# Semaphore raised by VectorE's own instructions instead of separate increments, in a four-layer graph kernel

**Profiler page.** How to read it: one execution, slowest core, us unless ns; L and a number is a source line. 1 busy time by engine, 2 the same in 40 slices (tenths; PEclk the granted TensorE clock), 3 DMA queues, 4 the chain that set the end, 5 groups by cost and what they waited for, 6 DMA issues and landing times.

```text
span 1962.5 us, 26182 instructions
## 1 busy us (share of the span) xinstructions
PE 1483.8 (76%) x8997; PEld 850.8 (43%) x8997; DVE 1497.1 (76%) x2539; ACT 804.7 (41%) x2292; POOL 1290.0 (66%) x1196
## 2 busy tenths in 40 slices
PE   3879588887878779797978789887978878792404
PEld 1545344444444545444444445445444544451202
DVE  1345887878797887879798888879798787969653
ACT  5454435353452535344353545354353535321101
POOL 2037776768767676767767676767767675776720
PEclk9888778777887888777788987786887878776655
DMA  4123433333342333333343333423243342112220
GB/s 134 54 55 80 66 78 59 88 59 66 47 84 60 67 78 59 88 24 90 57 67 78 64 84 60 88 24 90 57 67 78 58 89 24 28 26 29 26 17 5
DMA packets 106625, 120.25 MB, mean 61 GB/s; under 512 B 71486, under 2 KB 71614, under 8 KB 106430
## 3 DMA queue, kind: packets, MB, share of 16 engines
q0 software_dynamic: 36864, 37.82, 19.5%
q1 hardware_dynamic: 69566, 79.98, 13.0%
HBM read 109.27 MB, written 8.45 MB: 60 GB/s over the span
## 4 chain that ended last, share of the span: by engine, by line
DVE 49%; PE 26%; issue 10%; POOL 9%; ACT 3%; DMA 1%; DVEq 1%; POOLq 0%; SPq 0%; ACTq 0%
POOL slots L416 8%; PE ps_tr L657 8%; DVE slots L1071 7%; DVE slots L1070 6%; DVE lists L1267 5%; PE ps_tr L665 3%; PE ps_tr L646 3%; PE ps_misc L765 2%; PE ps_misc L836 2%; PE ps_prod L676 2%; DVE y_mid L1062 2%; DVE low L1063 2%; DVE slots L1110 2%; DVE merged L1071 1%; DVE stat_norm L1046 1%
## 5 line engine op out<-in xcount | busy, mean ns | idle before, releaser
L416 POOL DMA_INDIRECT slots<-h_rows,row_no x1152 | 1278.1, 1110 | 589.1 <-issue 345.5
L475 ACT ACTIVATE columns_t<-ps_tr 128x512 f32<-128x512 f32 (+1 forms) x160 | 93.5, 591 | 656.8 <-PE ps_tr L665 434.5
L657 PE MATMUL ps_tr<-adj_t,y_mid 128*128 128x512 bf16 x1024 | 302.4, 442 | 34.2 <-DVEq L1064 31.8
L1070 DVE TENSOR_TENSOR slots<-slots 128x512 f32<-128x512 f32 (+3 forms) x160 | 174.7, 1092 | 47.1 <-DMA slots<-h_rows,row_no 31.6
L657 PEld LDWEIGHTS ps_tr<-adj_t,y_mid 128*128 128x128 bf16 x1024 | 107.0, 112 | 202.3 <-issue 136.9
L1267 DVE MAX8 lists<-ps_key 128x8 f16<-128x1024 f32 x128 | 157.8, 1233 | 48.2 <-PE ps_key L746 32.5
L494 ACT ACTIVATE h<-x,stat_norm 128x64 f32<-128x64 f32 x384 | 128.0, 335 | 113.9 <-DVEq L1048 113.9
L1071 DVE TENSOR_TENSOR slots<-slots 128x512 f32<-128x512 f32 (+3 forms) x160 | 173.5, 1084 | 0.0
L630 PE MATMUL ps_tr<-ident_h,adj_n 128*128 128x128 f16 x1024 | 101.7, 263 | 80.0 <-ACT adj_t L475 39.9
L646 PE MATMUL ps_tr<-h_t,w_l_sb 65*128 65x512 f32 x192 | 155.7, 919 | 0.5 <-ACT h_t L475 0.5
L665 PE MATMUL ps_tr<-adj_t,low 128*64 128x512 bf16 x1024 | 149.4, 418 | 0.0
(11 more groups left out here) (210 smaller groups left out, 2578.9 us busy)
## 6 DMA issues: line engine op xcount, KB each, us to landing
adj_f<-in_adj SPq DMA_DIRECT2D x128, 512.0 KB, 4.6
slots<-h_rows,row_no POOLq DMA_INDIRECT x1152, 3.1
x<-in_x SPq DMA_DIRECT2D x16, 256.0 KB, 3.1
h_rows<-h SPq DMA_DIRECT2D x16, 256.0 KB, 2.9
out<-x SPq DMA_DIRECT2D x16, 256.0 KB, 2.6
xc<-in_L_gnn_W SPq DMA_DIRECT2D x1, 64.0 KB
w_sb<-in_L_gnn_W SPq DMA_DIRECT2D x2, 32.0 KB
h_rows<-zeros SPq DMA_DIRECT2D x2, 32.0 KB, 1.5
```

What stands on the lines that cost most here:

```text
L416: pool.indirect_dma_start(out=slots[:, slot_of(par, s), t * C:(t + 1) * C], out_offset=None, in_=table[par][:, :], in_offset=bass.Indirect ...
L475: act.activation(dst, view, ACT.Copy, scale=scale).then_inc(tr_free, 1)
L657: nc.tensor.matmul(dst[:, :], top_halves(pair_of)[:, j, :], adj_t[g % 3][:, columns[j]], start=(j == 0 and not begun), stop=False)
L1070: st.done(v.tensor_tensor(low_to, first, second, ALU.min))
```

**Timings so far.**

| what | value |
|---|---|
| measured time, median of 3 | 1961.05 us (1960.03 to 1966.52) |
| the profiled execution's own time | 1964.29 us |
| its span in the profile | 1962.5 us |
| VectorE busy | 1497.1 us (76%), 2539 instructions |
| TensorE busy | 1483.8 us (76%), 8997 instructions |
| GpSimd busy | 1290.0 us (66%), 1196 instructions |
| ScalarE busy | 804.7 us (41%), 2292 instructions |
| mean granted TensorE clock | 0.783 of full speed |

**Computes.**

```python
# --- layer 0 (adj_preln) ---
h = jnp.maximum(_layernorm(x, axis=-1), 0.0)
x = x + _L0_gnn_ref(h, adj, L0_gnn_kernel)      # relu(D^-1/2 (A+I) D^-1/2 h K)
# --- layer 1 (adj_preln) ---
h = jnp.maximum(_layernorm(x, axis=-1), 0.0)
x = x + _L1_gnn_ref(h, adj, L1_gnn_W, L1_gnn_b) # [h, Gh, GGh, GGGh] W^T + b
# --- layer 2 (adj_preln) ---
h = jnp.maximum(_layernorm(x, axis=-1), 0.0)
# neighbours dilated, weighted quantiles (0.25, 0.5, 0.75) over them, then an MLP
x = x + _L2_gnn_ref(h, adj, nodemask, L2_gnn_W1, L2_gnn_b1, L2_gnn_W2, L2_gnn_b2)
# --- layer 3 (adj_preln) ---
h = jnp.maximum(_layernorm(x, axis=-1), 0.0)
x = x + _L3_gnn_ref(h, adj, L3_gnn_weight, L3_gnn_bias)
return x
```

**Modification.** Wherever VectorE ran step(instruction) followed by sem_inc(semaphore), the instruction now raises that semaphore itself and no longer raises v_step. Where a later instruction of VectorE needs the result, VectorE waits for that same semaphore (key_read, product_read, agg and slot waits); elsewhere the wait is gone. In a full turn 45 such sem_inc instructions go. The semaphores flag_ready and result_ready, and the increment of misc_free in aggregate, repeated another one; their waiters use key_free, prod_free and agg_ready instead. Arithmetic, shapes and the order of the instructions stay as they were.

```diff
     MISC = numbered(turns, [("c", "spread"), ("c", "hid.0"), ("c", "hid.1"), ("c", "mlp")])
+    MISC_FREED = numbered(turns, [("c", "hid.0"), ("c", "hid.1"), ("c", "mlp")])
     PROD = numbered(turns, [("d", "lin3"), ("b", "lin0"), ("b", "lin1"), ("b", "v1"), ("b", "v2"), ("b", "v3")])
...
         rows_listed = sem("rows_listed")
-        flag_ready, over_ready = sem("flag_ready"), sem("over_ready")
+        over_ready = sem("over_ready")
         gathered = [[sem(f"gathered{i}_{k}") for k in range(2)] for i in range(2)]
...
         wide_summed = sem("wide_summed")
-        result_ready = sem("result_ready")
         out_done = sem("out_done")
...
             def store_result(g):
-                sp.wait_ge(result_ready, g + 1)
+                sp.wait_ge(prod_free, PROD["lin3", g] + 1)
                 settle(sp)
...
             def misc_turn(name, g):
-                at_least(pe, misc_free, MISC[name, g])
+                at_least(pe, misc_free, MISC_FREED[name, g])
...
             def spread_wide(g):
                 pe.wait_ge(wide_summed, g + 1)
-                misc_turn("spread", g)
+                misc_turn("hid.0", g)
                 for t in range(T):
...
             def hidden_rows(g, i):
+                if i == 0:
+                    pe.wait_ge(agg_ready, g + 1)
                 misc_turn(f"hid.{i}", g)
...
             def slow_pe(g):
-                pe.wait_ge(flag_ready, g + 1)
+                pe.wait_ge(key_free, KEY["over", g] + 1)
                 settle(pe)
...
             def slow_v(g):
-                dve.wait_ge(flag_ready, g + 1)
+                dve.wait_ge(key_free, KEY["over", g] + 1)
                 settle(dve)
...
             def norm_begin(name, g):
...
                 step(v.tensor_reduce(total, tiles(x[g % 4]), AX.X, ALU.add))
-                step(v.tensor_scalar(less_mean, total, -1.0 / C, None, ALU.mult))
-                dve.sem_inc(mean_ready, 1)
+                v.tensor_scalar(less_mean, total, -1.0 / C, None, ALU.mult).then_inc(mean_ready, 1)
...
                     step(v.tensor_tensor(rstd, rstd, scale_by, ALU.mult))
-                step(v.tensor_tensor(shift, less_mean, rstd, ALU.mult))
-                dve.sem_inc(rstd_ready, 1)
+                v.tensor_tensor(shift, less_mean, rstd, ALU.mult).then_inc(rstd_ready, 1)
...
             def split(value_and_rest, last):
...
                 step(v.tensor_tensor(rest, value, tops[:, :, 0:C], ALU.subtract))
-                step(v.tensor_tensor(last[:, :, 0:C], rest, tops[:, :, C:2 * C], ALU.subtract))
-                dve.sem_inc(parts_ready, 1)
+                v.tensor_tensor(last[:, :, 0:C], rest, tops[:, :, C:2 * C], ALU.subtract).then_inc(parts_ready, 1)
...
                 step(v.tensor_copy(parts_w[:, 1, :], agg_w[:, :]))
-                step(v.tensor_tensor(parts_w[:, 2, :], agg_w[:, :], parts_w[:, 1, :], ALU.subtract))
-                dve.sem_inc(wide_summed, 1)
+                v.tensor_tensor(parts_w[:, 2, :], agg_w[:, :], parts_w[:, 1, :], ALU.subtract).then_inc(wide_summed, 1)
...
                 step(v.tensor_tensor(three, three, last, ALU.add))
-                step(v.tensor_tensor(agg, agg, tiles(three), ALU.add))
-                dve.sem_inc(slots_read, 1)
-
-            def widest(to_16, values, left):
-
+                v.tensor_tensor(agg, agg, tiles(three), ALU.add).then_inc(slots_read, 1)
+
+            def widest(g, to_16, values, left):
+
+                key_read("compact", g)
                 step(v.max(out=to_16[:, 0:SLOTS], in_=values))
...
-            def free_key():
-                dve.sem_inc(key_free, 1)
+            def key_read(name, g):
+                dve.wait_ge(key_free, KEY[name, g] + 1)
...
             def degrees(g):
...
                 st.done(v.reciprocal(d0[par], root[:, :]))
-                step(v.tensor_scalar(s_root, root[:, :], 1e-7, None, ALU.add))
-                dve.sem_inc(wide_ready, 1)
+                v.tensor_scalar(s_root, root[:, :], 1e-7, None, ALU.add).then_inc(wide_ready, 1)
+                dve.wait_ge(wide_ready, g + 1)
                 st.done(v.tensor_reduce(wide_count[par][:, :], wide[par][:, :], AX.X, ALU.add))
...
             def select_wide(g):
-                step(v.tensor_tensor(place[:, :], read_key("place", g)[:, 0:T], wide[g % 2][:, :], ALU.mult))
-                free_key()
-                step(v.tensor_tensor(select[:, :, :], places[:, :].unsqueeze(1).to_broadcast([P, T, P]),
-                                     place[:, :].unsqueeze(2).to_broadcast([P, T, P]), ALU.is_equal))
-                dve.sem_inc(select_ready, 1)
+                v.tensor_tensor(place[:, :], read_key("place", g)[:, 0:T], wide[g % 2][:, :], ALU.mult)\
+                    .then_inc(key_free, 1)
+                key_read("place", g)
+                v.tensor_tensor(select[:, :, :], places[:, :].unsqueeze(1).to_broadcast([P, T, P]),
+                                place[:, :].unsqueeze(2).to_broadcast([P, T, P]), ALU.is_equal)\
+                    .then_inc(select_ready, 1)
...
             def wide_keys(g):
-                step(v.tensor_tensor(key_w[:, :], read_key("compact", g), key_row[:, :], ALU.mult))
-                free_key()
+                v.tensor_tensor(key_w[:, :], read_key("compact", g), key_row[:, :], ALU.mult).then_inc(key_free, 1)
...
                 step(v.tensor_scalar(dropped[:, :], key_row[:, :], key_1, None, ALU.is_equal))
-                step(v.scalar_tensor_tensor(dropped[:, :], key_row[:, :], key_2, dropped[:, :], ALU.is_equal, ALU.add))
-                dve.sem_inc(dropped_ready, 1)
+                v.scalar_tensor_tensor(dropped[:, :], key_row[:, :], key_2, dropped[:, :], ALU.is_equal, ALU.add)\
+                    .then_inc(dropped_ready, 1)
...
             def wide_pair(g):
...
                 step(v.tensor_scalar(pair[:, :], keys, key_1, None, ALU.is_equal))
-                step(v.scalar_tensor_tensor(pair[:, :], keys, key_2, pair[:, :], ALU.is_equal, ALU.add))
-                free_key()
-                step(v.tensor_scalar(key_own[:, :], ident_h[:, :], self_mask[:, 0:1], None, ALU.mult))
-                dve.sem_inc(pair_ready, 1)
+                v.scalar_tensor_tensor(pair[:, :], keys, key_2, pair[:, :], ALU.is_equal, ALU.add).then_inc(key_free, 1)
+                v.tensor_scalar(key_own[:, :], ident_h[:, :], self_mask[:, 0:1], None, ALU.mult).then_inc(pair_ready, 1)
...
             def wide_lists(g):
-                step(v.max(out=by_others, in_=read_key("cross", g)[:, 0:P]))
-                free_key()
+                v.max(out=by_others, in_=read_key("cross", g)[:, 0:P]).then_inc(key_free, 1)
+                key_read("cross", g)
                 st.done(v.tensor_scalar(crowd[:, :], by_others[:, SLOTS - 1:SLOTS], self_mask[:, 0:1], 1024.0, ALU.mult,
...
                                      lost.unsqueeze(1).to_broadcast([P, LIST, 2 + SLOTS]), ALU.is_equal))
-                step(v.tensor_tensor(over_b[:, :], crowd[:, :], over[:, :], ALU.add))
-                dve.sem_inc(over_ready, 1)
+                v.tensor_tensor(over_b[:, :], crowd[:, :], over[:, :], ALU.add).then_inc(over_ready, 1)
                 st.done(v.tensor_copy(lists[:, COLS * SLOTS:COLS * SLOTS + 1], self_mask[:, 0:1]))
...
             def flag_crowds(g):
-                step(v.tensor_scalar(flag[:, g % 3:g % 3 + 1], read_key("over", g)[:, 0:1], P + 0.5, None, ALU.is_gt))
-                free_key()
-                dve.sem_inc(flag_ready, 1)
+                v.tensor_scalar(flag[:, g % 3:g % 3 + 1], read_key("over", g)[:, 0:1], P + 0.5, None, ALU.is_gt)\
+                    .then_inc(key_free, 1)
...
             def row_list(g, t):
-                step(v.max(out=lists[:, t * SLOTS:(t + 1) * SLOTS], in_=read_key(f"row{t}", g)))
-                free_key()
+                v.max(out=lists[:, t * SLOTS:(t + 1) * SLOTS], in_=read_key(f"row{t}", g)).then_inc(key_free, 1)
...
             def row_numbers(g):
+                key_read(f"row{T - 1}", g)
                 step(v.tensor_scalar(row_no_f[:, :], lists[:, :], 0.0, -1.0, ALU.max, ALU.mult))
-                step(v.tensor_scalar(row_no[g % 2][:, :], row_no_f[:, :], float(N), None, ALU.add))
-                dve.sem_inc(rows_listed, 1)
+                v.tensor_scalar(row_no[g % 2][:, :], row_no_f[:, :], float(N), None, ALU.add).then_inc(rows_listed, 1)
...
+            def product_read(name, g):
+                dve.wait_ge(prod_free, PROD[name, g] + 1)
+
             def layer0_out(g):
                 dve.wait_ge(prod_full, PROD["lin0", g] + 1)
-                step(v.scalar_tensor_tensor(y, by_tile(ps_prod), 0.0, over_c(d0[g % 2]), ALU.max, ALU.mult))
-                dve.sem_inc(prod_free, 1)
+                v.scalar_tensor_tensor(y, by_tile(ps_prod), 0.0, over_c(d0[g % 2]), ALU.max, ALU.mult)\
+                    .then_inc(prod_free, 1)
+                product_read("lin0", g)
                 step(v.tensor_tensor(tiles(x[g % 4]), tiles(x[g % 4]), y, ALU.add))
...
```

(23 more changed lines are left out.)

**Predicted.** VectorE and TensorE were taken to bound the kernel by turns; 55 to 60% of some 6.8 us saved, 3.9 us per turn over 15.5 turns, gave 60 us less: 1901 us, range 1872 to 1930 us.

**After the run.** The kernel now needs 5.3% less time.

The changed kernel takes 1861.19 us (median of 4 runs, 1848.89 to 1863.87) beside 1963.78 us (1960.03 to 1971.14) before: a ratio of 0.9465, 95% interval 0.9419 to 0.9511, or 102.6 us less. The forecast was 1901 us with a range of 1872 to 1930 us. The direction was right, the size was not: 60 us were forecast.

The account below looks back on a forecast made before the run.

Parts of the forecast that it names:

- What the change saves on VectorE: Per full turn, 45 increments at 0.10 us (4.5 us) plus up to 0.12 us of overlap at about 35 places (4.2 us).
- How much reaches the end: Share of VectorE's saving that shortens the kernel: 55 to 60% of some 6.8 us, 3.9 us per turn over 15.5 turns.
- what VectorE saves there becomes waiting: In the row lists and MLP, TensorE has little pause, so VectorE's saving turns into waits for keys and products.
- TensorE's 26% of the chain: Part of the chain of the turn that ended last lying on TensorE, 26%, its share growing as VectorE gets faster.
- the rival named: TensorE, with fewer pauses, gets a clock below 0.783 and its chain part outgrows VectorE's saving: 1975 us; chance of slower 0.02.
- no limit yet: GpSimd's gathers with issue time take 101.5 us per turn, 9 us under the old turn and 5 us under the new.
- the turn that was forecast: A turn of about 106.6 us after the change, down from 110.5 us.

**Why the size was wrong and the direction right.**

**Main cause.** The 102.6 us (1963.78 to 1861.19 us) come in the main from VectorE's own instruction stream. Per turn it lost 45 separate increments and some 30 of its waits for its own instructions, 7.7 us of its own time, which is busy time and idle times of up to 0.16 us (101.5 to 93.8 us). Its longer waits came to 10.1 us per turn before and after, so the mean of ten middle turns fell by 7.7 us, from 111.6 to 103.9 us. (That is one profiled execution each, 1964.29 and 1848.89 us; the second is 12 us faster than the median, and by 102.6 in place of 115.4 us a typical turn saves some 6.8 us.) TensorE's granted clock in the last stretch of a turn is full in some turns and lower in others. Turns that are equal in this fell by 7.3 us at the lower clock (112.2 to 104.9 us, without the turns that wait for gathers) and by 8.5 us at full clock (106.2 us, one turn, to 97.7 us).

Two further comparisons have TensorE's pauses filled with 14 matmuls per turn, so that the last stretch has full clock in all ten turns on both sides. There the change alone took the time from 1878.18 to 1829.18 us, only 49 us, as VectorE then waits for gathered rows in every turn. With 8 of 72 gathers left out on the changed side as well, the turn went from 105.8 to 97.9 us, 7.9 us, and the time to 1757.77 us. That pair is not quite even: the gathers were left out on one side only (the other side waits 0.4 us at most for them in its middle turns), and the mean granted clock is 0.831 and 0.857.

**What the change saves on VectorE: right.** The prediction had 4.5 us for the increments and up to 4.2 us for the waits, 6.8 us likely. With the increments gone and all waits kept VectorE's own time fell by 3.8 us and the kernel took 1885.28 us; dropping the waits too brought 3.9 us more. Together 7.7 us, inside the 4.5 to 8.7 us. The price of an increment came out at 0.084 us instead of 0.10 us. In the kernel's time the first half was worth 76 us and the second 24 us: with all waits kept three of ten turns have full clock in the last stretch and no middle turn is held by the gathers; without these waits the gathers hold five of ten turns.

**How much reaches the end: the step that failed.** The prediction took 55 to 60% of the saving, 3.9 us per turn, and said of the rest that "what VectorE saves there becomes waiting", from TensorE's 26% of the chain. The term was mis-sized by nearly a factor of two: 7.7 us per turn arrived in the profiled execution, some 6.8 us in a typical one. No row gave this share either: 26% off leaves 74%, which is 5.0 us per turn or 78 us. The share of the chain on TensorE was read as a fixed floor. In the last 36 to 47 us of the turn, where the row lists and the MLP stand, VectorE's long waits for TensorE exist only at the lower granted clock. There the stretch went from 47.3 to 44.1 us and about 2 us became waiting; at full clock it went from 41.0 to 36.3 us and almost nothing did.

**The granted clock: the rival named had the wrong sign, and its opposite was missing.** The prediction let a busier TensorE be granted less than 0.783. The profiled execution of the changed kernel shows 0.812, its other runs 0.797 to 0.806. The last stretch had full clock in four of ten turns where it had it in one. The clock matters by itself: seven runs of the unchanged kernel lie between 1945.15 us (granted clock 0.797) and 1970.49 us (0.780), and with the old VectorE program and 14 matmuls per turn put into TensorE's pauses the granted clock rose to 0.831 and the time fell to 1878.18 us. In a lower-clock turn of the kernel before TensorE paused twice just ahead of the fall, 1.8 us for the wide sum and 2.2 us for the aggregate; the pauses ended at 951.9 and 957.6 us, and the clock was 1.00 until 959.6 us and 0.50 from 959.9 us on. In the changed kernel the pauses are 1.4 and 1.7 us. The Trainium skill, TensorE: Matmul & The Clock Gate, Part 1 (The HAM clock gate), says that "the default state is throttled, and activity releases the throttle"; the filled kernel agrees, 0.831 against 0.783.

The gain by the clock is smaller than it looks. In the profile those turns of the changed kernel that have no wait for gathers take 104.9 us with the lower clock in the last stretch (two turns) and 97.7 us with the full one (three turns). In the old mix of nine and one that makes 104.2 us, 7.4 us under the 111.6 us of before; in the new mix of six and four 102.0 us, 2.2 us more. This is an estimate from one execution.

**GpSimd: "no limit yet" held only for the turn that was forecast.** For a turn of 106.6 us it was right: with the increments gone and all waits kept the turn is 106.7 us and the middle turns are not held by gathers. But the gathers take 101.4 us per turn, and a turn of 97.7 us can't repeat: the next one or two wait for rows, 2.7 to 5.1 us. The measured mean of 103.9 us is 1.9 us over the 102.0 us worked out above, and VectorE's waits for rows come to 1.9 us per turn. So clock and gathers nearly cancel, 7.4 + 2.2 - 1.9 = 7.7 us; that the sum equals VectorE's own saving is chance. With full clock in the last stretch of all ten turns the changed kernel took 1829.18 us and waited for gathers in every one; with 8 gathers fewer 1757.77 us.

**What stays open.** Which turns get the full clock is not explained by the two pauses alone. In the kernel before the one turn with full clock has the same pauses, 1.8 and 2.2 us, as the turn before it without; with 45 increments added to the changed kernel they are 1.5 and 1.7 us and none of ten turns has full clock, with all waits kept 1.6 and 1.8 us and three have it, in the changed kernel 1.4 and 1.7 us and four have it. The pauses earlier in the turn differ as well, and no run separates them.

**What to carry to other kernels.**

Where one engine's queue paces a turn, let its instructions raise the semaphores themselves and wait only where data is reused: price the increment by the gap in the timeline and the wait by the overlap of a pair that has none between, and count both. A share of the chain on TensorE need not be a floor for the rest while its granted clock is below 1.00: compare the same stretch at both clocks before deciding how much of a saving will be absorbed. Then look for the next engine whose total per turn is within a few per cent of the new turn; here GpSimd at 101.4 us.

**What the runs showed of the hardware.**

- A separate increment on VectorE cost 0.084 us where VectorE had just waited for its own instruction (45 of them made 3.8 us per turn). Put back without these waits, 45 cost 1.5 us, 0.03 us on average, some of them still behind a wait; between two MAX8 one was free (2.36 us for the pair with and without it).
- Two VectorE instructions without a wait between them overlapped by 0.08 to 0.10 us in the rows read. The Trainium skill, VectorE: DVE Perf Modes, The DRAIN you can't avoid, says that a next operation that is not held starts earlier than the end of the drain; the pair at 2.36 us against 2.50 us with a wait agrees.
- Matmuls whose result is thrown away made a whole kernel faster by 83 us, through the granted clock: in the kernel before the same stretch of work took 41.0 us at 1.00 and 47.3 us at 0.82, and with the pauses filled it was at 1.00 in all ten turns.
